# Nine taps on two engines in place of four, and linear parts ahead of the column stage

## The diff under test

The engines' shares of the nine taps change: PETAPS goes from (2, 3) to (3, 4), VectorE makes all the others (t = 3 to 8 of the first half, t = 4 to 8 of the second), and the taps of ScalarE and the adds of GpSimd are dropped. Tanh waits for VectorE directly, and the order of tanh and gating is new. In the column stage a bank holds its 8 columns as (h w) in place of (w h), so the linear part reads eight adjacent columns of xT and the passes write with a stride; four of the eight linear parts are issued before the wait for all earlier jobs.

```diff
-PETAPS = (2, 3)
-SIDETAPS, SIDERING = 2, 3
+SEEDS = 4
+PETAPS = (3, 4)
...
-        SILU_ORDER = [(0, 0), (0, 1), (1, 0), (0, 2), (1, 1), (0, 3), (1, 2), (1, 3)]
+        TANH_ORDER = [(0, 0), (0, 1), (0, 2), (1, 0), (0, 3), (1, 1), (1, 2), (1, 3)]
...
-                dst = xT3[:, :, 8 * j:8 * j + 8].rearrange("p h w -> p w h")
-                v.scalar_tensor_tensor(dst, bank[2 + n % NBANK][0:C, :].rearrange("p (w h) -> p w h", w=8), out0i[0:C, 0:1], dst,
+                dst = xT3[:, :, 8 * j:8 * j + 8]
+                v.scalar_tensor_tensor(dst, bank[2 + n % NBANK][0:C, :].rearrange("p (h w) -> p h w", w=8), out0i[0:C, 0:1], dst,
                                        ALU.add, ALU.add).then_inc(job_add, 1)
...
+                def next_seeds(count, seed):
+
+                    for j in range(count):
+                        n = job[0] + j
+                        drained(n - NBANK)
+                        apart(pe)
+                        seed(bank[2 + n % NBANK], j)
+
-                def resample(count, per_bank, product, before={}, seed=None):
+                def resample(count, per_bank, product, before={}, seed=None, seeded=0):
...
-                        if n >= NBANK:
+                        if n >= NBANK and j >= seeded:
                             drained(n - NBANK)
                             apart(pe)
-                        if seed:
+                        if seed and j >= seeded:
                             seed(bank[2 + n % NBANK], j)
...
+                def linear(b, j):
+                    mm(b[0:C, :], lins[0:C, :], xT3[:, :, 8 * j:8 * j + 8], start=True, stop=False, skip_group_check=True)
+
+                next_seeds(SEEDS, linear)
                 all_drained()
                 resample(W, 8, lambda b, k, w: mm(
-                    b[0:C, k * H:(k + 1) * H], y13p[:, w, :], K["down"], start=False, stop=True, skip_group_check=True),
-
-                    seed=lambda b, j: mm(b[0:C, :], lins[0:C, :], xT3[:, :, 8 * j:8 * j + 8].rearrange("p h w -> p w h"),
-                                         start=True, stop=False, skip_group_check=True))
+                    b[0:C, :].rearrange("p (h w) -> p w h", w=8)[:, k], y13p[:, w, :], K["down"], start=False, stop=True, skip_group_check=True),
+                    seed=linear, seeded=SEEDS)
...
                 def tanh(g, q):
 
-                    act.wait_ge(conv_done, img * 8 + (4 * g + q + 1))
+                    act.wait_ge(dve_taps, img * 8 + (4 * g + q + 1))
...
-                TANH_AFTER = {}, {2: [(0, 0)], 4: [(0, 1)], 7: [(1, 0)], 8: [(0, 2)], 9: [(1, 1), (0, 3)]}
-
-                SIDE_AFTER = [min(2 * q + 2, 7) for q in range(4)]
-
-                def side_taps(g, q):
...
-                    for k in range(SIDETAPS):
-                        t = 9 - SIDETAPS + k
-                        ac(side[0:C, n % SIDERING, k].rearrange("p (h w) -> p h w", w=W), tap_of(g, q, t),
-                           ACT.Copy, scale=wconv[0:C, g, t:t + 1]).then_inc(side_ready, 1)
+                TANH_AFTER = {}, {0: [(0, 0)], 1: [(0, 1)], 2: [(0, 2)], 5: [(1, 0)], 6: [(0, 3)], 8: [(1, 1)]}
...
-                for n in range(8):
-                    pool.wait_ge(side_ready, img * 8 * SIDETAPS + SIDETAPS * (n + 1))
-                    for k in range(1, SIDETAPS):
-                        tt(side[0:C, n % SIDERING, 0], side[0:C, n % SIDERING, 0], side[0:C, n % SIDERING, k], ALU.add).then_inc(side_summed, 1)
-                        pool.wait_ge(side_summed, (img * 8 + n) * (SIDETAPS - 1) + k)
-                    pool.wait_ge(dve_taps, img * 8 + (n + 1))
-                    part = u[0:C, n * QUART:(n + 1) * QUART]
-                    tt(part, part, side[0:C, n % SIDERING, 0], ALU.add).then_inc(conv_done, 1)
...
-                    for t in range(PETAPS[g], 9 - SIDETAPS):
+                    for t in range(PETAPS[g], 9):
...
-                SILU_AFTER = [(0, 0)], [(0, 1)], [(1, 0), (0, 2)], [(1, 1), (0, 3), (1, 2), (1, 3)]
+                SILU_AFTER = [(0, 0), (0, 1)], [(1, 0), (0, 2)], [(1, 1), (0, 3)], [(1, 2), (1, 3)]
```

More of the change, by code:

```diff
@@ L153, in build @@
         xT = sb("xT", L)
-        ARENA = 40649
+        ARENA = 40660
         arena = sb("arena", ARENA)
@@ L219, in build @@
         dtraw, expn, onep, den, aclip = (take(NC * R, ring_at + k * NC * R) for k in range(5))
-        side = take(SIDERING * SIDETAPS * QUART, ring_at0).rearrange("p (s k n) -> p s k n", s=SIDERING, k=SIDETAPS)
         ot = take(NBLK * C, gm_at)
@@ L302, in build @@
         in_ready, in_read = sem("in_ready"), sem("in_read")
-        taps_ready, taps_read, conv_done, tanh_done, silu_done = sem("taps_ready"), sem("taps_read"), sem("conv_done"), sem("tanh_done"), sem("silu_done")
-        side_ready, side_summed, dve_taps = sem("side_ready"), sem("side_summed"), sem("dve_taps")
+        taps_ready, taps_read, tanh_done, silu_done = sem("taps_ready"), sem("taps_read"), sem("tanh_done"), sem("silu_done")
+        dve_taps = sem("dve_taps")
         abs_ready, spe_ready, onep_ready, ln_ready = sem("abs_ready"), sem("spe_ready"), sem("onep_ready"), sem("ln_ready")
@@ L1030, in _ @@
                             tanh(*part)
-                        if k - 1 in SIDE_AFTER:
-                            side_taps(g, SIDE_AFTER.index(k - 1))
                 for o in range(2):
@@ L1069, in _ @@
                             tokens_out(t)
+                        if o == 0 and b == 0:
+                            tanh(1, 2)
                         if o == 0 and b == 1:
-                            tanh(1, 2)
                             tanh(1, 3)
@@ L1395, in taps @@
                         i = v.scalar_tensor_tensor(dst, src, wconv[0:C, g, t:t + 1], dst, ALU.mult, ALU.add)
-                        if t < 8 - SIDETAPS:
+                        if t < 8:
                             own(i)
@@ L1402, in silu @@
                 def silu(g, q):
-                    dve.wait_ge(tanh_done, img * 8 + (SILU_ORDER.index((g, q)) + 1))
+                    dve.wait_ge(tanh_done, img * 8 + (TANH_ORDER.index((g, q)) + 1))
                     part = slice(g * L + q * QUART, g * L + (q + 1) * QUART)
```

## What the kernel has to compute

```python
# layer 0: x = x + conv0(groupnorm(x)), conv0 at an upsampled grid:
h = upsample(x) @ W1.T + b1
h = coef0 + coef1 * h + coef2 * h * h        # the term coef1 * h is linear in x
h = lowpass(h @ W2.T + b2)[::2, ::2]         # rows, then columns
# layer 1: x = x + conv1(groupnorm(x))
xi = x @ w_in                                # 96 -> 192 channels
xi = silu(conv3x3_depthwise(xi, w_conv) + b_conv)
xs = cross_scan(xi)                          # rows, columns, both reversed
dts, Bs, Cs = xs @ x_proj_weight
y = selective_scan(xs, dts, As, Bs, Cs) + xs * Ds
out = layernorm(merge(y)) @ w_out
```

## Where the time went without the edit

| | |
|---|---|
| time, median of 3 runs | 1515.49 us (1514.88 to 1521.52) |
| the profiled execution | 1524.41 us, span 1522.6 us on core 7 |
| spans of cores 0 to 7 | 1504.8, 1505.3, 1486.5, 1507.8, 1503.2, 1494.6, 1503.5, 1522.6 us |
| their mean granted TensorE clock | 0.947, 0.945, 0.958, 0.947, 0.944, 0.962, 0.946, 0.929 |
| busy on core 7 | TensorE 1328.9, VectorE 903.8, ScalarE 696.8, GpSimd 528.1 us |
| granted clock, 190 to 215 us (column stage) | 1.00 on cores 0, 1, 2 and 5, 0.50 on cores 3, 4, 6 and 7 |
| gap of TensorE ahead of the column stage, core 7 | from 186.26 to 187.67 us |

### Profiler output for the unedited kernel

How to read it: one execution, slowest core, us unless ns; L and a number is a source line. 1 busy time by engine, 2 the same in 40 slices (tenths; PEclk the granted TensorE clock), 3 DMA queues, 4 the chain that set the end, 5 groups by cost and what they waited for, 6 DMA issues and landing times.

```text
span 1522.6 us, 45839 instructions; the slowest of 8 cores (1486.5 to 1522.6 us)
## 1 busy us (share of the span) xinstructions
PE 1328.9 (87%) x19928; PEld 940.1 (62%) x19928; DVE 903.8 (59%) x1320; ACT 696.8 (46%) x1538; POOL 528.1 (35%) x697
## 2 busy tenths in 40 slices
PE   5899999378889997879989999992889999888897
PEld 5887863145556864447888778531555578554577
DVE  2512247967883358993453213499599623699654
ACT  2344307335664446654334441263466543466451
POOL 7000004624665205564220000065066630266541
PEclk9999959789999999999989997796899999899999
DMA  4000000001000000020000000000010000100001
GB/s 79 2 1 1 1 0 0 0 1 24 4 4 3 2 11 14 4 44 3 17 27 2 1 1 1 0 0 0 2 24 4 3 2 2 22 4 3 2 3 43
DMA packets 25733, 13.84 MB, mean 9 GB/s; under 512 B 24704, under 2 KB 25280, under 8 KB 25408
## 3 DMA queue, kind: packets, MB, share of 16 engines
q1 hardware_dynamic: 24336, 10.62, 3.5%
q10 hardware_dynamic: 1200, 0.30, 0.2%
HBM read 4.57 MB, written 3.15 MB: 5 GB/s over the span
## 4 chain that ended last, share of the span: by engine, by line
PE 71%; DVE 19%; issue 6%; ACT 1%; DMA 1%; DVEq 1%; ACTq 0%; SPq 0%; PEldq 0%
PE bank L896 9%; DVE arena L1395 9%; PE bank L660 6%; PE bank L648 6%; PE bank L879 5%; PE bank L839 4%; PE bank L804 4%; PE bank L731 4%; PE bank L825 4%; PE bank L743 3%; PE bank L777 3%; PE bank L529 3%; PE bank L628 3%; PE bank L673 3%; DVE r L1475 2%
## 5 line engine op out<-in xcount | busy, mean ns | idle before, releaser
L1475 DVE TENSOR_TENSOR r<-a,tri 128x768 f16<-128x768 f16 x256 | 217.3, 850 | 5.7 <-PE bank L804 5.7
L384 POOL TENSOR_TENSOR arena<-arena 128x384 f32<-128x384 f32 x128 | 142.8, 1116 | 151.1 <-ACT arena L1117 134.2
L1117 ACT ACTIVATE arena<-bank 128x384 f32<-128x384 f32 x256 | 126.3, 493 | 142.5 <-PE bank L804 142.3
L1223 POOL TENSOR_TENSOR arena<-wsuf,arena 128x96 f32<-128x96 f32 x256 | 122.7, 499 | 173.0 <-ACT wsuf L1091 173.0
L1223 POOL TENSOR_TENSOR arena<-ecum,arena 128x96 f32<-128x96 f32 x256 | 116.3, 478 | 129.4 <-PE bank L879 118.1
L1395 DVE SCALAR_TENSOR_TENSOR arena<-arena,wconv 96x1024 f32<-96x1024 f32 x72 | 147.5, 2057 | 18.7 <-ACT arena L1027 16.7
L804 PE MATMUL bank<-r,after 128*128 128x384 f16 x512 | 127.4, 331 | 32.7 <-DVE r L1475 31.3
L1524 DVE TENSOR_TENSOR arena<-arena,bank 96x512 f32<-96x512 f32 x64 | 63.7, 996 | 145.8 <-PE bank L896 145.8
L896 PE MATMUL bank<-arena 32*32 32x128 f32 x3072 | 139.7, 274 | 1.6 <-ACT arena L1148 1.6
L1051 ACT ACTIVATE arena<-arena 96x256 f32<-96x256 f32 x256 | 136.5, 535 | 2.6 <-DVEq L345 2.6
L1148 ACT ACTIVATE arena<-bank 96x512 f32<-96x512 f32 x128 | 75.7, 594 | 130.8 <-PE bank L879 130.8
(11 more groups left out here) (169 smaller groups left out, 2288.7 us busy)
## 6 DMA issues: line engine op xcount, KB each, us to landing
arena<-dec SPq DMA_DIRECT2D x4, 780.0 KB, 8.3
arena<-in_x SPq DMA_DIRECT2D x2, 1536.0 KB, 12.8
out<-arena SPq DMA_DIRECT2D x8, 384.0 KB, 2.9
cst<-in_consts SPq DMA_DIRECT2D x1, 483.0 KB, 6.9
wbc<-in_wbc SPq DMA_DIRECT2D x1, 192.0 KB, 5.8
arena<-in_W2T ACTq DMA_DIRECT2D x1, 144.0 KB, 7.9
arena<-in_W ACTq DMA_DIRECT2D x1, 144.0 KB, 14.4
w1t<-in_W1T SPq DMA_DIRECT2D x1, 144.0 KB, 14.6
```

The lines of the kernel that those rows point to most:

```text
L384: return eng.tensor_tensor(mk[:, c % WRING].rearrange("p (r t) -> p r t", r=R), ee[:, c % WRING].rearrange("p (r t) -> p r t", r=R), gm3[: ...
L1223: return tt(own_rows(c), rc(weight)[:, c, :].rearrange("p (g r) -> p g r", g=HALF).unsqueeze(3).broadcast_to((128, HALF, RH, N)), tok3[:, ...
L1475: v.tensor_tensor(r16[:, c % 2].rearrange("p k (t r) -> p k t r", r=R), a16[:, :, R * c:R * c + R].unsqueeze(2).broadcast_to((128, 2, Q, R ...
```

## Expected

VectorE was taken to bound the convolution and a chain of TensorE the column stage. From 1515 us, minus 37 (convolution), about 8 (column stage) and about 17 (one fall fewer) gave 1453 us, between 1432 and 1477 us.

## Measured

Run time went down by 4.9%.

The kernel took 1443.24 us (median of 4 runs, 1437.59 to 1444.27) against 1515.18 us before: a ratio of 0.9508, 95% interval 0.9473 to 0.9543, or 72 us less. The forecast was 1453 us, between 1432 and 1477 us.

What follows compares the result with a forecast made beforehand.

Steps and rivals of the forecast that it cites:

- The convolution: Convolution stage: VectorE bounds it; without GpSimd's adds its operations take 1.29 us, saving 18 us an image, 37 us in all.
- the first tap: Convolution stage: VectorE's first tap starts about 1.7 us later, because TensorE makes one more tap in each of two half-quarters.
- The column stage at the full clock: Column stage: four linear parts move into the 1.4 us hole, adjacent reads may help; 1.5 to 7 us an image.
- the halving: Column stage: reading eight adjacent columns together may halve a linear part at the full clock.
- the sixteen passes of a job: Column stage, adverse case: strided bank writes double their 1.33 us; with VectorE's taps staying 2057 ns, about 1560 us; slower 0.02.
- The clock: TensorE around the column stage: with the hole filled, most falls of the granted clock should go.
- a step of 18 us a fall: Core spans: 1486 us with no fall of the granted clock, about 1504 with one, 1522 with two.
- the hole as the only cause: Ahead of the column stage: the granted clock fell around TensorE's 1.4 us hole on core 7, in both images.
- the term of 17 us: Slowest core: one fall of the granted clock fewer saves about 17 us.

## Afterwards

### Why the prediction was right, and which term was mis-sized

The main causes of the 72 us (1515.2 to 1443.2 us) are two. GpSimd's adds had held up VectorE's operations in the convolution, and with them gone the convolution is 18.0 us an image shorter (94.8 to 76.8 us). And the column stage is 8.8 us an image shorter at the full clock (32.6 to 23.8 us) and no longer falls to the half clock, which it did in 7 of 16 cases (8 cores, 2 images). The work saved comes to 2 x (18.0 + 8.8) = 53.6 us; what remains of the 72 us, 18 us, fits the falls, whose removal alone gave 20.7 us.

**The convolution: right in size and in mechanism.** The forecast was that VectorE bounds this stage, that its operations are long only where they meet GpSimd's adds, and that 37 us go in both images. Measured: 44 operations in 56.1 us where 36 took 73.7 us, gating 9.5 us for 13.7 us, the first tap 9.8 us after the first projection where it came 8.1 us after it, and 36 us in all. With GpSimd's adds taken out and ScalarE's side taps left in, the same VectorE operation took 1280 ns instead of 2057 ns, and the kernel was 59 us faster than with the adds (1423.6 for 1483.0 us). That also prices what the change gives back: that kernel leaves two taps of each half out, and its convolution took some 65.5 us; with one of them made on TensorE and one on VectorE, as in the kernel after, it takes 76.8 us.

The trace before shows how an add held VectorE up. Chain of waits on core 7 (start us, us, what) and two adds of the same stretch in its timeline:

```profile
244.95 1.28 DVE arena L1395
246.26 3.27 DVE arena L1395
249.56 3.27 DVE arena L1395
```

```profile
245.18 3.27 POOL L1213 TENSOR_TENSOR arena<-arena 96x1024 f32<-96x1024 f32 x1 [3.86 <-DVE arena L1395]
248.40 3.34 POOL L1209 TENSOR_TENSOR arena<-arena 96x1024 f32<-96x1024 f32 x1
```

The operation that was under way when the add began took its usual 1.28 us; each of the two that began under an add ended about 1.08 us after that add, as if they had done nearly all of their work behind it. On every core and in both images each of the 16 adds held up one operation of VectorE in this way, 14 taps and 2 gatings, and each of these ended 1.08 or 1.09 us after its add. The Trainium skill, SBUF — State Buffer, Who interferes with whom, says that a VectorE instruction with two SBUF inputs contends with a GpSimd instruction that reads SBUF, and calls their shared pair of ports "an exclusive lock". The trace agrees: both kinds of operation read two SBUF tensors, the taps took 1.29 or 3.26 us, and they stood at 1.28 us as soon as GpSimd was still.

**The column stage at the full clock: the term that was mis-sized.** The forecast allowed 1.5 to 7 us an image and took some 8 us for both. Measured: 8.8 us an image, 17.6 us in both. The hole, TensorE's idle 1.41 us ahead of the stage, goes; eight linear parts fall from 1.73 to 0.87 us (6.9 us), and VectorE's last addition, which had the same stride, falls from 1.30 to 0.75 us. The forecast treated the halving as a possibility, although a projection of 512 adjacent columns already took 0.86 us in the trace before, and left the addition out. Chain of waits on core 2 before (the projection) and on core 3 after (the addition):

```profile
218.90 0.86 PE bank L693 x2
```

```profile
204.35 0.75 DVE xT L447
```

This is the 10 us by which the forecast was too high. With both orders of the bank the sixteen passes of a job took 1.33 us. The Trainium skill, SBUF — State Buffer, says under Door 1: The DMA port swizzle that "any non-contiguous PSUM access pattern significantly slows down matmuls"; these passes, which write 64 float32 columns at a distance of eight, do not show it, and the measurement decides for this shape. A small slowdown could still hide in it: a pass of 64 columns took 83 ns (1.33 us for sixteen) in either order, where by the linear parts' pace, 0.43 us for 512 columns, 64 columns would be an estimated 54 ns.

**The clock: right that the falls go, wrong on what one costs and on what it takes.** The forecast took a step of 18 us a fall from the spans of 1486, about 1504 and 1522 us, and subtracted 17 us for one fall fewer. A fall, that is a column stage at the half clock, cost 9.8 us in the stage itself (42.4 for 32.6 us), and the stretch behind the convolution was 1 us longer on the images with a fall. Two falls of this size are some 22 us of the 36 us between cores 7 and 2; the rest lay in other stages. The steps were not clean either: core 5 had no fall, and its span was 1494.6 us. That the term of 17 us still fits is luck: the slowest core of the profiled execution had two falls of some 11 us to lose, and not one of 18 us. Two idle matmuls in the hole of the otherwise unchanged kernel took all falls away and gave 20.7 us (1498.0 for 1518.7 us).

The forecast also named the hole as the only cause. It is one: with the hole back in the finished kernel 10 of 16 column stages fell, and the kernel took 1474.2 us. But with the hole filled by four linear parts in the old layout, at 1.73 us each, all 16 fell with no idle time at all, during the third or fourth of these parts, and it took 1475.2 us. Each half of the column change, put on the new convolution without the other, is worth nothing that can be measured (the new convolution with the old column stage: 1474.1 us); both together are worth 31 us (1443.2 us), of which 17.6 us is the shorter stage at the full clock and the rest, by difference, the falls. To keep the clock, the work in the hole had to be work that TensorE does at its full pace: two idle matmuls or four linear parts at 0.87 us did it, four at 1.73 us did not. Which property of the slow parts the clock answers to is not shown, and it stays open why some cores fall and others don't after the same hole.

**A new wait, and a short fall behind it.** In the convolution of the kernel after, ScalarE loads the table for tanh (1.28 us) and computes the first tanh before it reads the next projection out of its bank, and TensorE waits 2.0 us. Chain of waits on core 3 (start us, us, what):

```profile
239.53 1.28 ACT L1007
240.82 1.06 ACT arena L1007
241.88 0.59 ACT arena L1015
242.51 5.37 PE bank L714 x8
```

Core 6 has the same wait, and the same eight matmuls behind it are shorter:

```profile
242.31 3.67 PE bank L714 x8
```

The stretch around it on core 3 and on core 6 (length, then busy us and count of TensorE, its weight loads, VectorE, ScalarE and GpSimd; the granted clock is third from the end):

```profile
240.00:248.00 8.00, 5.99 (x11) 2.03 (x10) 7.82 (x7) 4.05 (x6) 0.00 (x0) 0.79 0.00 0
240.00:248.00 8.00, 5.99 (x15) 2.23 (x15) 7.82 (x7) 5.74 (x8) 0.00 (x0) 1.00 0.00 0
```

On core 3 the granted clock fell to its half level for some microseconds behind the wait, the eight matmuls took 1.7 us more, and VectorE waited 1.9 us for its next taps; on core 6 it stayed at 1.00. These are the two times of the convolution, 76.8 and 75.1 us.

### What to carry to other kernels

When one engine's operation of one shape has two durations in a trace, look at what runs beside it: dropping 16 GpSimd adds an image and giving VectorE 8 operations more made the convolution 18 us an image shorter. When TensorE's granted clock differs between cores in a stage, look at what TensorE does just ahead of it, and test it with idle matmuls in the hole before moving real work there; here what was moved kept the clock only when it ran at full pace (four linear parts at 0.87 us), and not at half of it (1.73 us). A float32 operand read with a long stride cost twice here on TensorE (1.73 us for 0.87 us) and nearly so on VectorE (1.30 us for 0.75 us), and the price of a contiguous one stood in the same trace.

### What the runs showed of the hardware that was not expected

- TensorE's clock fell to the half level while it was busy without a gap, in 16 of 16 cases, during the third or fourth of four matmuls whose operand was read at a stride of 256 bytes (1.73 us for 512 columns at the granted 1.00). The same matmuls took 1.76 us at 0.50: at this stride the half clock costs the linear part nothing, whereas the sixteen passes went from 1.33 to 2.51 us.
- The same strided linear parts, each followed by sixteen short passes, left the clock at 1.00 in 16 of 16 cases, once the hole ahead of them held two matmuls of 512 adjacent columns.
- Reading eight adjacent float32 at a time, and then jumping 256 bytes, was as fast as fully contiguous: 0.87 us for 0.86 us. VectorE's addition of the same shape went from 1.30 to 0.75 us.
- A GpSimd add of 96 x 1024 took 2.7 to 3.35 us. A VectorE operation that began under one ended 1.08 us after it, and so took 3.26 us for 1.29 us; one that was already under way when the add began was not delayed.
